# A local attention layer rewritten: P times x through a folded Wv Wo, P turned on VectorE, exponentials head by head

## The chip, the cores and the metric

The kernel runs on one core of one Trainium2 chip. The metric is the device time of one launch in microseconds (us). Engines: TensorE (PE, with its weight loads as PEld), VectorE (DVE), ScalarE (ACT), GpSimd (POOL) and SyncE (SP), which here only issues transfers. Each engine works through its own list in order; semaphores tie the lists together. All data is float32 except the masks.

## The reference, cut to what matters

A first attention (stage A, not changed) is followed by six layers. `x` is 4 sequences of 512 tokens of 128 features; 16 heads of 64, window 32.

```
for i in range(6):
    t = shift_tokens(x)                        # upper 64 features come from the token before
    q, k, v = split(t @ Wqkv[i])               # each 512 x 1024
    q, k = l2norm(q) * qs, l2norm(k) * ksc     # per head, then rotated by position
    for each window w of 32 queries:           # keys: its own 32 and the 32 before
        sim  = q_w @ k_w.T * 8, masked         # 32 x 64
        out_w = softmax(sim) @ v_w
    x = out @ Wo[i] + x
    h = layernorm(shift_tokens(x)) @ W1[i] + b1[i]
    x = (h_a * gelu(h_gate)) @ W2[i] + b2[i] + x
```

## The kernel before, in words

Stage B works through 6 layers x 4 sequences = 24 batches (`i`), each of four tiles of 128 tokens (`t`); `g = 4i + t` counts tiles. Every engine runs the same list of 96 slots and a few more that empty the pipeline. A slot holds the steps of several tiles: the projections of tile g, the turning of q and k of g-1, the scores of g-2, the products of g-3 and the output projection of g-4, with a piece of the FFN of batch i-2 in slots t=1, 2, 3. `live` leaves out what does not exist, `lagged` gives the tile behind.

In a slot, PE masks and multiplies the scores (`mask_scores`, `scores`, L1133 and L1144, 64x32 tiles of its array), projects q and k in four pieces of 512 columns (`project`, L1070) into two banks PJ that take turns, turns the rotated and normalized q and k (`turn_qk`, L1084) into two banks TR, turns P (`turn_p`, L1097), projects v (`project_v`, L1123), multiplies P by v (`product`, L1161), turns the result o (`turn_o`, L1109) and multiplies it by Wo (`project_o`, L1173). FFN: `turn_xn` L1182, `expand` L1193, `contract` L1202. `turn_x` (L1052) turns the next tile's x.

ACT squares each projection (L1292), copies turned q and k, P and o out of PSUM (L1305, L1311, L1327), copies v (L1321), takes the exponentials in place in two pieces of 128x512 (L1334), and does GELU, for which a function table is loaded before it and another behind it (L1362). DVE rotates (L1408), sums squares (L1417), makes the inverse norms in twelve small steps (L1430, L178 to L183), finds the row maximum and subtracts it (L1463, L1465), sums rows (L1473), scales o (L1483), gates (L1499) and adds the residuals. POOL adds the two halves of the rotation (L1558) and multiplies q and k by their inverse norms (L1567). SP moves v into a layout by windows (`vp`) by transfers from SBUF to SBUF, and the shifted y.

The order around the change is fixed by the order of calls in each engine's `slot` function.

Of the kernel before, what the change touches and what calls it, by code (L numbers as in the profile page):

```python
# [8 lines left out]
BF16 = mybir.dt.bfloat16  # L9
I32 = mybir.dt.int32  # L10
# [55 lines left out]
def window_masks():  # L66
# [5 lines left out]
    return np.where(np.stack([inner, first], 1), 0.0, NEG).astype(mybir.dt.np(BF16))  # L72


def build(nc, a, out):

    ctx = ExitStack()
    with ctx:
# [9 lines left out]
        masks = keep("masks", [P, 2, 2 * WIN], BF16)  # L88
# [99 lines left out]
RN_STEPS = 1 + RSQRT_STEPS  # L188
LN_STEPS = 4
# [760 lines left out]
def stage_b(nc, ctx, banks, a, out, x, ident, identb, masks, y, W, WF, tab, tab_base):  # L950

# [3 lines left out]
    def sem(name):  # L960
# [34 lines left out]
    qk_mm, v_mm, tr_mm, s_mm, pt_mm, o_mm, ot_mm, wo_mm, xn_mm, ga_mm, y2_mm, xt_mm = (
        sem(n + "_filled") for n in ("qk", "v", "qkT", "scores", "pT", "o", "oT", "wo", "xnT", "ffn", "y2", "xT"))

    sq_ev, tr_ev, v_ev, p_exp, pt_ev, ot_ev, xnd, xn_ev, ge_ev, xt_ev = (
        sem(n) for n in ("squared", "qkT_copied", "v_copied", "p_exp", "pT_copied", "oT_copied", "y_normed",
                         "hT_copied", "gelu", "xT_copied"))  # L1000
# [682 lines left out]
```

## Time and profile before

| | |
|---|---|
| median of 3 runs | 2200.41 us (2199.84 to 2203.24) |
| the profiled execution | 2204.84 us, its span 2203.1 us |
| PE busy | 2024.7 us (92%) |
| DVE busy | 1806.2 us (82%) |
| ACT busy | 1412.3 us (64%) |
| POOL busy | 1096.8 us (50%) |
| mean granted clock of PE | 0.979 of full |

The shares are means over stage A (about the first 400 us), the layers and the emptying of the pipeline (about the last 100 us). The layers are read from stretches in their middle. Matmuls overlap each other, so what one costs is read from its start and the start of what follows, not from its duration. A float32 multiplication has two records, a transpose one.

### The profile page before, as it was taken

Reading aid. Unit: us, or ns where it says so; the run is one execution under the profiler, and the core shown is the slowest. Engines: PE = TensorE matmul, PEld = TensorE weight load, DVE = VectorE, ACT = ScalarE, POOL = GpSimd, SP = SyncE. Lnnn points to the kernel's source line nnn. Section 1 sums busy time; section 2 is a strip of 40 time slices with the busy share of each in tenths; the row PEclk is TensorE's granted clock in tenths of the full one; section 3 lists DMA queues with packets and bytes.
Section 4 is the critical chain, followed back from the end, with each engine's and each line's share of the span. In section 5 each row is a group of like instructions: output and inputs, shape, how many; then the busy total and the mean of one; then the engine's idle time right before and its main releaser. Section 6 shows DMA issues by size and latency. Waiting matters only on the chain. (4 is left out here: it accounts for less than half of the span.)

```text
span 2203.1 us, 81865 instructions
## 1 busy us (share of the span) xinstructions
PE 2024.7 (92%) x33762; PEld 1350.7 (61%) x33762; DVE 1806.2 (82%) x4122; ACT 1412.3 (64%) x2941; POOL 1096.8 (50%) x1163
## 2 busy tenths in 40 slices
PE   5899998589999999999999999999999999999984
PEld 4555655356666666666666666666666666666662
DVE  4667776698888888888988888888988888898862
ACT  3766675255776667666766676666766676667663
POOL 0555554365555555555555555555555555555520
PEclk8999999799999999999999999999999999999997
DMA  4100000023222223322232222322223222222220
GB/s 131 60 1 1 1 1 1 1 57 100 75 75 64 63 61 108 74 62 62 58 114 73 68 62 66 109 70 70 59 65 111 61 68 65 62 73 62 67 74 24
DMA packets 116056, 136.80 MB, mean 62 GB/s; under 512 B 50388, under 2 KB 63064, under 8 KB 114920
## 3 DMA queue, kind: packets, MB, share of 16 engines
q1 hardware_dynamic: 113080, 129.31, 22.1%
q8 instruction: 270, 4.42, 0.9%
q10 hardware_dynamic: 2608, 2.26, 0.3%
q14 instruction: 98, 0.80, 0.1%
HBM read 23.87 MB, written 1.09 MB: 11 GB/s over the span
## 5 line engine op out<-in xcount | busy, mean ns | idle before, releaser
L1567 POOL TENSOR_TENSOR b_qk<-b_qk,b_rn 128x512 f32<-128x512 f32 x384 | 388.7, 1045 | 552.4 <-DVE b_rn L183 552.4
L1558 POOL TENSOR_TENSOR b_qk<-b_rot 128x512 f32<-128x512 f32 x384 | 487.0, 1277 | 243.1 <-DVE b_rot L1408 242.9
L1408 DVE TENSOR_TENSOR b_rot<-bank,tab 128x1024 f32<-128x1024 f32 x384 | 462.8, 1221 | 140.1 <-ACT b_sq L1292 136.5
L1070 PE MATMUL bank<-W,b_xT 128*128 128x512 f32 x768 | 411.3, 618 | 8.5 <-DVE b_rot L1408 7.1
L1292 ACT ACTIVATE b_sq<-bank 128x512 f32<-128x512 f32 x384 | 230.2, 600 | 224.2 <-PE bank L1070 222.5
L1084 PEld LDWEIGHTS bank<-ident,b_qk 128*128 128x128 f32 x1536 | 187.0, 142 | 170.9 <-issue 152.3
L1084 PE MATMUL bank<-ident,b_qk 128*128 128x128 f32 x1536 | 236.6, 277 | 9.3 <-POOL b_qk L1567 8.7
L641 POOL TENSOR_TENSOR pr<-pr,rinv 128x128 f32<-128x128 f32 (+3 forms) x256 | 175.0, 723 | 139.6 <-DVE rinv L864 139.6
L1417 DVE TENSOR_REDUCE b_ssq<-b_sq 128x16 f32<-128x1024 f32 x192 | 224.2, 1208 | 0.0
L1123 PE MATMUL bank<-W,b_xT 128*128 128x512 f32 x384 | 211.9, 634 | 12.5 <-DVE b_rot L1408 12.4
L1321 ACT ACTIVATE b_v<-bank 128x512 f32<-128x512 f32 x192 | 114.8, 598 | 152.2 <-PE bank L1123 152.2
L1144 PEld LDWEIGHTS bank<-b_kT,b_qT 64*32 64x32 f32 x12288 | 135.7, 105 | 119.9 <-issue 119.8
L1173 PE MATMUL bank<-W,b_oT 128*128 128x128 f32 x1536 | 207.0, 281 | 0.9 <-ACT b_oT L1327 0.9
L1173 PEld LDWEIGHTS bank<-W,b_oT 128*128 128x128 f32 x1536 | 185.9, 191 | 11.4 <-ACT b_oT L1327 1.1
L1362 ACT ACT_TABLE_LOAD x144 | 184.8, 1283 | 2.6
L796 ACT ACTIVATE pr<-pr,negm 128x256 f32<-128x256 f32 (+3 forms) x256 | 140.3, 551 | 66.4 <-DVE negm L840 66.4
L1161 PE MATMUL bank<-b_vp,b_pT 64*32 64x64 f32 x12288 | 167.4, 224 | 16.8 <-DVE b_gT L1499 13.6
L1144 PE MATMUL bank<-b_kT,b_qT 64*32 64x64 f32 x12288 | 167.6, 224 | 6.7 <-issue 6.7
L840 DVE CUSTOM_DVE_ANT_0 pr<-bank,bias,nsn 128x256 f32<-128x256 f32 (+3 forms) x256 | 125.5, 546 | 55.6 <-PE bank L677 55.6
L1161 PEld LDWEIGHTS bank<-b_vp,b_pT 64*32 64x32 f32 x12288 | 134.3, 105 | 56.3 <-DVE b_gT L1499 29.3
L1070 PEld LDWEIGHTS bank<-W,b_xT 128*128 128x128 f32 x768 | 122.1, 192 | 59.8 <-issue 33.3
L1193 PE MATMUL bank<-b_hT,WF 128*128 128x512 f32 (+1 forms) x288 | 142.6, 619 | 16.5 <-ACT b_hT L1355 12.5
(162 smaller groups left out, 3426.0 us busy)
## 6 DMA issues: line engine op xcount, KB each, us to landing
b_vp<-b_v SPq DMA_DIRECT2D x576, 128.0 KB
b_vp<-b_v SPq DMA_DIRECT2D x336, 64.0 KB
W<-in_L_ffn_Wqkv SPq DMA_DIRECT2D x6, 1536.0 KB, 8.1
bias<-bias_rows SPq DMA_DIRECT2D x4, 1024.0 KB, 9.6
W<-in_L_ffn_Wo SPq DMA_DIRECT2D x6, 512.0 KB, 7.9
b_xs<-y SPq DMA_DIRECT2D x24, 128.0 KB
b_xs<-y SPq DMA_DIRECT2D x24, 127.0 KB
WF<-b_next_WF SPq DMA_DIRECT2D x5, 537.0 KB, 4.0
```

What stands on the lines that cost most here:

```text
L1070: pe.matmul(PJ[j % 2][:, :], xT[:, t * P:(t + 1) * P], cols(W, i, WSZ, O_QKV + 512 * j, 512), start=True, stop=True).then_inc(qk_mm, 1)
L1084: last = pe.transpose(TR[j % 2][:, q * P:(q + 1) * P], qk[:, t % 2, j, q * P:(q + 1) * P], ident[:, :])
L1123: pe.matmul(PJ[j][:, :].rearrange("p (q d) -> p q d", d=DH), xT[:, t * P:(t + 1) * P], w[:, j], start=True, stop=True).then_inc(v_mm, 1)
L1144: last = pe.matmul(SC[e][rows, q * 2 * WIN:(q + 1) * 2 * WIN], qT[half, t % 2, q, rows], kT[half, q, at:at + 2 * WIN], start=False, stop=True,
L1161: last = pe.matmul(OB[e][rows, q * DH:(q + 1) * DH], pT[half, q, rows], vp[half, t % 2, w, q * DH:(q + 1) * DH], start=True, stop=True)
L1173: last = pe.matmul(TR[1][:, 0:P], oT[:, q, :], w[:, q * P:(q + 1) * P], start=q == 0, stop=q == PAIRS - 1)
L1292: act.activation(sq[:, j, :], PJ[j % 2][:, :], ACT.Square).then_inc(sq_ev, 1)
L1362: act.activation(one[:, 1 + kind:2 + kind], one[:, 0:1], ACT.Exp if kind else ACT.Gelu).then_inc(tables_in, 1)
L1408: dve.tensor_tensor(rot2[:, j % 2, :, :].rearrange("p k (h d) -> p k h d", d=DH), PJ[j % 2][:, :].rearrange("p (h d) -> p h d", d=DH).unsq ...
L1417: dve.tensor_reduce(ssq[:, t % 2, HEADS * part:HEADS * (part + 1)], sq[:, 2 * part:2 * part + 2, :].rearrange("p j (h d) -> p (j h) d", d=DH),
L1558: pool.tensor_tensor(halves(qk[:, t % 2, j, :]), halves(rot2[:, j % 2, 0, :]), halves(rot2[:, j % 2, 1, :])[:, :, ::-1, :], ALU.add).then_ ...
L1567: pool.tensor_tensor(half, half, scale, ALU.mult).then_inc(normd, 1)
```

## The change: what it does

- Attention output is computed as sum over heads of (P_h x)(Wv_h Wo_h). `turn_values` and `fold_values` make the 16 products Wv_h Wo_h of 128x128 (`vo`) once a layer, in four pieces. `turn_windows` and `copy_windows` put x with tokens on partitions, once as it is and once shifted by 32 (`xw`). `mix` multiplies them by P, four windows on four row groups of 32 rows, into all four banks of PJ and TR (`Z`); `copy_z` copies them out; `attend` multiplies by `vo`. project_v, product, turn_o, project_o, the copies of v and o, and SP's transfers of v are gone.
- P is turned by DVE in blocks of 32x32 (`turn_p`) and not by PE; its copy on ACT is gone. POOL multiplies P by the inverse sums first (`normalize_p`); DVE's scaling of o is gone.
- q is not normalized. ACT takes the exponentials straight from PSUM, head by head, 16 instructions of 128x64, with the inverse norm of q as scale and minus the maximum times that norm as bias. DVE's subtraction is gone, two small products come.
- DVE keeps three steps of the inverse norms; the Newton steps are four instructions each on POOL, twelve in all.
- The masks are added in eight pieces of 32x32 on the diagonal and beside it.
- FFN: each chunk's table loads stand around it, the third chunk and contract go to slots t=0 and t=1 of the next batch. FFN weights take turns in two buffers. `rot2` has four buffers.

```diff
-            def turn_p(i, t, j, fed): ...
-            def turn_o(i, t, j, fed): ...
-            def project_v(i, t, j, fed, before): ...
-            def product(i, t, pairs): ...
-            def project_o(i, t, pairs): ...
...
             def project(i, t, j):
+                wait(pe, rot, 4 * g + j - 1)
+                if j < 2:
+                    wait(pe, z_ev, NWIN * (g - 4) + j + 1)
...
+            def turn_windows(i, t):
+                pe.transpose(OB[1][:, P:2 * P], xT[:, WIN + t * P:WIN + (t + 1) * P], ident[:, :])
+                pe.transpose(OB[1][:, 2 * P:3 * P], xT[:, t * P:(t + 1) * P], ident[:, :]).then_inc(xw_mm, 1)
+            def mix(i, t):
+                g = NT * i + t
+                if live(i, t, -3):
+                    pe.wait_ge(rot, 4 * (g + 3) + 4)
+                if live(i, t, -2):
+                    pe.wait_ge(tr_ev, 4 * (g + 2) + 4)
+                pe.wait_ge(xw_ev, g + 1)
+                pe.wait_ge(ptd, g + 1)
+                for back in range(2):
+                    for w in range(NWIN):
+                        rows = slice(WIN * w, WIN * w + WIN)
+                        last = pe.matmul(Z[w][:, :].rearrange("p (h n) -> p h n", h=HEADS), xw[rows, t, back, :],
+                                         pT[rows, :, 1 - back, :], start=back == 0, stop=back == 1)
+                last.then_inc(z_mm, 1)
+            def attend(i, t, f, fold):
+                g = NT * i + t
+                wait(pe, z_ev, NWIN * (g + 1))
+                wait(pe, resid, g)
...
+                if f:
+                    pe.wait_ge(ge_ev, 3 * f[0] + f[1] + 1)
+                if fold:
+                    pe.wait_ge(vo_ev, NB * fold[0] + fold[1] + 1)
+                for h in range(HEADS):
+                    last = pe.matmul(OB[0][:, 0:P], zT[:, h, :], vo[:, (i // NB) % 2, h, :], start=h == 0,
+                                     stop=h == HEADS - 1)
+            def turn_values(layer, piece, g): ...       # 2 transposes of Wv
+            def fold_values(layer, piece): ...          # 4 products Wv_h Wo_h
...
+            def copy_z(i, t):
+                act.wait_ge(z_mm, NT * i + t + 1)
+                for w in range(NWIN):
+                    act.activation(zT[:, :, WIN * w:WIN * w + WIN], Z[w][:, :].rearrange("p (h n) -> p h n", h=HEADS),
+                                   ACT.Copy).then_inc(z_ev, 1)
             def exponentials(i, t, e):
-                row = pr[:, t % 2, :, e, :]
-                act.activation(row, row, ACT.Exp).then_inc(p_exp, 1)
+                for q in range(PAIRS):
+                    h = 2 * q + e
+                    last = act.activation(pr[:, t % 2, q, e, :], SC[e][:, 2 * WIN * q:2 * WIN * (q + 1)], ACT.Exp,
+                                          bias=nb[:, e, q:q + 1], scale=rn[:, t, h:h + 1])
+                last.then_inc(p_exp, 1)
...
+            def turn_p(i, t):
+                dve.wait_ge(pnd, g + 1)
+                wait(dve, z_mm, g)
+                dve.transpose(pT[:, :, :, :].rearrange("p h b n -> p (h b n)"),
+                              pr[:, t % 2, :, :, :].rearrange("p q e k -> p (q e k)")).then_inc(ptd, 1)
...
+            def newton(i, t):                           # POOL, after DVE's seeds
+                for k in range(NEWTON):
+                    pool.tensor_tensor(t1, root, root, ALU.mult).then_inc(newt, 1)
+                    pool.wait_ge(newt, at + POOL_NEWTON * k + 1)
...
+            def normalize_p(i, t):
+                pool.wait_ge(invd, NT * i + t + 1)
+                p = pr[:, t % 2, :, :, :].rearrange("p q e k -> p (q e) k")
+                pool.tensor_tensor(p, p, rinv[:, :].unsqueeze(2).broadcast_to([P, HEADS, 2 * WIN]),
+                                   ALU.mult).then_inc(pnd, 1)
```

PE's list before, from the end of a slot into the next, in the middle of a layer (L1097 turns P, L1123 projects v, L1109 turns o, L1161 is the product, L1173 the output projection, L1052 turns x, L1133 masks, L1144 scores, L1070 projects q and k):

```order
L1097 MATMUL bank<-ident,b_pr 128x128 x4
L1123 MATMUL bank<-W,b_xT 128x512
L1109 MATMUL bank<-ident,b_o 128x128 x4
L1161 MATMUL bank<-b_vp,b_pT 32x64 x32
L1173 MATMUL bank<-W,b_oT 128x128 x4
L1052 MATMUL bank<-ident,b_yc 128x128
L1173 MATMUL bank<-W,b_oT 128x128 x4
L1133 MATMUL bank<-masks,identb 128x512 x2
L1144 MATMUL bank<-b_kT,b_qT 32x64 x32
L1070 MATMUL bank<-W,b_xT 128x512
L1144 MATMUL bank<-b_kT,b_qT 32x64 x32
L1084 MATMUL bank<-ident,b_qk 128x128 x4
```

PE's list in the changed kernel at the same place (L1154 attend, L1065 turns x, L1069 and L1070 turn the windows of x, L1138 mix, L1109 masks, L1120 scores, L1082 projects q and k, L1095 turns them):

```order
L1154 MATMUL bank<-b_vo,b_zT 128x128 x16
L1065 MATMUL bank<-ident,b_yc 128x128
L1069 MATMUL bank<-ident,b_xT 128x128
L1070 MATMUL bank<-ident,b_xT 128x128
L1138 MATMUL bank<-b_pT,b_xw 128x512 x8
L1109 MATMUL bank<-masks,identb 32x512 x8
L1120 MATMUL bank<-b_kT,b_qT 32x64 x32
L1082 MATMUL bank<-W,b_xT 128x512
L1120 MATMUL bank<-b_kT,b_qT 32x64 x32
L1095 MATMUL bank<-ident,b_qk 128x128 x4
L1082 MATMUL bank<-W,b_xT 128x512
L1095 MATMUL bank<-ident,b_qk 128x128 x4
```

The slot now ends with mix into the banks that the next slot's first projection and transposes write.

ACT's list before, from the last turned k of a slot to the next slot's first square (L1292 squares, L1305 copies q or k, L1311 P, L1321 v, L1327 o, L1285 and L1286 x, L1362 loads a table, L1334 exponentials):

```order
L1292 ACTIVATE b_sq<-bank 128x512
L1305 ACTIVATE b_kT<-bank 128x4x128
L1311 ACTIVATE b_pT<-bank 128x512
L1321 ACTIVATE b_v<-bank 128x512
L1311 ACTIVATE b_pT<-bank 128x512
L1327 ACTIVATE b_oT<-bank 128x512
L1321 ACTIVATE b_v<-bank 128x512
L1327 ACTIVATE b_oT<-bank 128x512
L1285 ACTIVATE b_xT<-bank 64x128
L1286 ACTIVATE b_xT<-bank 64x128
L1362 ACT_TABLE_LOAD
L1362 ACTIVATE b_one<-b_one 1x1
```

ACT's list in the changed kernel at the same place (L1278 squares, L1291 copies q or k, L1314 GELU, L1353 loads a table, L1306 exponentials, L1263 and L1264 copy x, L1271 its windows, L1297 Z):

```order
L1314 ACTIVATE b_gel<-bank,b_WF_odd 128x512
L1278 ACTIVATE b_sq<-bank 128x512
L1291 ACTIVATE b_kT<-bank 128x4x128
L1353 ACT_TABLE_LOAD
L1353 ACTIVATE b_one<-b_one 1x1
L1306 ACTIVATE b_pr<-bank,b_nb,b_rn 128x64 x16
L1263 ACTIVATE b_xT<-bank 64x128
L1264 ACTIVATE b_xT<-bank 64x128
L1271 ACTIVATE b_xw<-bank 128x256
L1297 ACTIVATE b_zT<-bank 128x16x32 x4
L1278 ACTIVATE b_sq<-bank 128x512
L1291 ACTIVATE b_qT<-bank 128x512
```

The copies of x and of Z, for which PE's next slot waits, stand behind the sixteen exponentials.

## Rows read from the trace of the kernel before

**Rows 1.** Busy time by engine, one stretch: start:end us, us, then each engine.
```profile
1284.00:1568.00 284.00, 273.31 (x5187) 184.73 (x5187) 251.25 (x500) 193.70 (x366) 152.36 (x148) 1.00 0.28 75
```

**Rows 2.** Order of time on PE, one slot: start us, us, line, tile, count.
```profile
1301.80 0.59 PE L1133 MATMUL bank<-masks,identb 128*128 128x512 bf16 x2
1302.33 0.86 PE L1144 MATMUL bank<-b_kT,b_qT 64*32 64x64 f32 x64
1303.11 1.12 PE L1070 MATMUL bank<-W,b_xT 128*128 128x512 f32 x2
1304.17 0.86 PE L1144 MATMUL bank<-b_kT,b_qT 64*32 64x64 f32 x64
1304.96 0.66 PE L1084 MATMUL bank<-ident,b_qk 128*128 128x128 f32 x4
1305.45 1.02 PE L1070 MATMUL bank<-W,b_xT 128*128 128x512 f32 x2
1306.31 0.60 PE L1084 MATMUL bank<-ident,b_qk 128*128 128x128 f32 x4
1306.75 1.88 PE L1193 MATMUL bank<-b_hT,WF 128*85 128x512 f32 x4
1308.46 1.02 PE L1070 MATMUL bank<-W,b_xT 128*128 128x512 f32 x2
...
1311.06 0.60 PE L1097 MATMUL bank<-ident,b_pr 128*128 128x128 f32 x4
...
1313.63 0.86 PE L1161 MATMUL bank<-b_vp,b_pT 64*32 64x64 f32 x64 [0.20 <-DVE b_gT L1499]
...
1316.71 1.16 PE L1173 MATMUL bank<-W,b_oT 128*128 128x128 f32 x8
...
1318.71 2.86 PE L1202 MATMUL bank<-WF,b_gT 128*128 128x128 f32 x24
1321.41 0.60 PE L1133 MATMUL bank<-masks,identb 128*128 128x512 bf16 x2
```

**Rows 3.** The same view, four slots later.
```profile
1393.30 0.60 PE L1133 MATMUL bank<-masks,identb 128*128 128x512 bf16 x2
```

**Rows 4.** Grouped by form, PE: xcount, busy us, mean ns, idle before.
```profile
L1161 PE MATMUL bank<-b_vp,b_pT 64*32 64x64 f32 x12288 | 167.4, 224 | 16.8 <-DVE b_gT L1499 13.6 <-issue 1.8 <-DMA b_vp<-b_v 1.1
...
L677 PE MATMUL bank<-kT_a,qT_a 64*128 64x512 f32 x128 | 36.1, 641 | 0.0
```

**Rows 5.** Grouped by form, DVE.
```profile
L1408 DVE TENSOR_TENSOR b_rot<-bank,tab 128x1024 f32<-128x1024 f32 x384 | 462.8, 1221 | 140.1 <-ACT b_sq L1292 136.5 <-POOL b_qk L1558 0.2
...
L1465 DVE TENSOR_TENSOR b_pr<-bank,b_mx 128x512 f32<-128x512 f32 x192 | 132.7, 691 | 6.6
...
L182 DVE SCALAR_TENSOR_TENSOR b_nt<-b_nt,b_ssq 128x32 f32<-128x32 f32 x222 | 42.6, 192 | 7.6
```

**Rows 6.** Grouped by form, POOL.
```profile
L1558 POOL TENSOR_TENSOR b_qk<-b_rot 128x512 f32<-128x512 f32 x384 | 487.0, 1277 | 243.1 <-DVE b_rot L1408 242.9
...
L1567 POOL TENSOR_TENSOR b_qk<-b_qk,b_rn 128x512 f32<-128x512 f32 x384 | 388.7, 1045 | 552.4 <-DVE b_rn L183 552.4
...
L641 POOL TENSOR_TENSOR pr<-pr,rinv 128x128 f32<-128x128 f32 x64 | 25.7, 402 | 139.6 <-DVE rinv L864 139.6
```

**Rows 7.** Order of time on ACT, a square and the copy behind it.
```profile
1326.12 0.60 ACT L1292 ACTIVATE b_sq<-bank 128x512 f32<-128x512 f32 x1 [0.26 <-PE bank L1070]
1326.62 0.59 ACT L1305 ACTIVATE b_qT<-bank 128x512 f32<-128x512 f32 x1
```

**Rows 8.** The same view at the end: layernorm, then a table load.
```profile
2174.67 1.65 ACT L1347 ACTIVATE b_xn<-b_xs,b_nmean,b_rn 128x128 f32<-128x128 f32 x4 [15.21 <-DVE b_nmean L1439]
2176.33 1.28 ACT L1362 ACT_TABLE_LOAD   x1
2177.63 0.20 ACT L1362 ACTIVATE b_one<-b_one 1x1 f32<-1x1 f32 x1
```

**Rows 9.** Grouped by form, ACT.
```profile
L1305 ACT ACTIVATE b_qT<-bank 128x512 f32<-128x512 f32 x192 | 115.4, 601 | 37.8 <-PE bank L1084 37.8
...
L1347 ACT ACTIVATE b_xn<-b_xs,b_nmean,b_rn 128x128 f32<-128x128 f32 x96 | 39.6, 483 | 46.0 <-DVE b_nmean L1439 46.0
...
L1355 ACT ACTIVATE b_hT<-bank,WF 128x512 f32<-128x512 f32 x24 | 18.5, 772 | 0.0
```

More of the change, by code:

```diff
@@ L990, in stage_b @@
     mv = sb("mv", [P, NT, 2])
+    minus = sb("minus", [P, NT])
     nmean = sb("nmean", [P, NT])
     one = sb("one", [1, 3])
[L995 to L1000, printed above, removed]
@@ new lines, in turn_values, with fold_values @@
+            def turn_values(layer, piece, g):
+                n = NB * layer + piece
+                wait(pe, wa_ld, attn_ready(layer))
+                wait(pe, resid, g - 4)
+                wait(pe, vo_ev, n)
+                for k in range(2):
+                    c = O_QKV + 2 * INNER + (2 * piece + k) * P
+                    last = pe.transpose(OB[0][:, k * P:(k + 1) * P], cols(W, NB * layer, WSZ, c, P), ident[:, :])
+                last.then_inc(fw_mm, 1)
+            def fold_values(layer, piece):
+                pe.wait_ge(fw_ev, NB * layer + piece + 1)
+                for k in range(2):
+                    wo = cols(W, NB * layer, WSZ, O_WO + (2 * piece + k) * P, P)
+                    for e in range(2):
+                        last = pe.matmul(OB[0][:, (2 * k + e) * P:(2 * k + e + 1) * P], wvT[:, k, e, :], wo,
+                                         start=True, stop=True)
+                last.then_inc(fm_mm, 1)
@@ L1264, in slot @@
[L1264 to L1274 removed]
+                    if t == 1 and j == 1 and live(i - 3):
+                        contract(i - 3, g)
@@ new lines, in slot @@
+                    if f and j == expand_after(f[1]):
+                        expand(*f, g)
+                    if fold and j == 1:
+                        turn_values(*fold, g)
+                    if fold and j == 2:
+                        fold_values(*fold)
+                if live(i, t, 4):
+                    attend(*lagged(i, t, 4), f, fold)
+                if f:
+                    pe.wait_ge(gtd, 3 * f[0] + f[1] + 1)
+                if t == 1:
+                    wait(pe, yd, i - 2)
@@ L1276, in _ @@
+                if live(i):
+                    wait(pe, xw_ev, g)
+                    if live(i, t, -1):
+                        turn_x(*lagged(i, t, -1))
+                    turn_windows(i, t)
+                if live(i, t, 3):
+                    mix(*lagged(i, t, 3))
             pipeline(slot)
```

529 lines of the change are left out of this document (221 added, 308 removed).

## The prediction

> **What bounds the kernel now.** I read the page's busy shares first, then the busy time of a steady stretch, then the order of time on TensorE (PE) and ScalarE (ACT) in one tile's slot, and last the grouped durations. In a stretch of 284 us in the middle of the layers PE is busy for 273.3 us at the full granted clock (1.00 of 2.4 GHz), VectorE (DVE) 251.3, ACT 193.7, GpSimd (POOL) 152.4 [rows 1]. So PE is the bound. A batch (four tile slots) takes 1393.30 - 1321.41 = 71.9 us [rows 2, 3], or 17.97 us a slot; PE is busy for 273.3 / 284 of that, 17.3 us. What stands below is worked out from where one piece of PE work starts and the next starts, since durations overlap.
>
> **PE, part by part.** [rows 2] give the steps: masks 0.53, each half of the scores 0.8, a projection 0.86 (1.06 behind the scores), four transposes 0.44 to 0.49, expand 1.71, contract 2.70. What the change replaces is all from 1311.06 to 1318.71 except turn_x (a transpose, 0.11): 7.5 us, of which about 0.3 is a wait for the gate, so 7.2: transposes of P and of o, the v projection, product and project_o. The masks leave with it: 7.7. What comes:
> - attend: 16 multiplications of the form of project_o's 8. Those 8 take from 1316.71 to 1318.71 less turn_x, 1.9 us; so 3.8.
> - turn_windows: two transposes, 0.22.
> - masks in 8 pieces of 32x32: half as much streaming if they run side by side as the scores do; 0.4, bounds 0.2 and 1.7 (8 x 0.21, one after the other).
> - mix: 8 multiplications of 32 rows by 512 columns. One alone streams as long as a projection, 0.86, so one after the other 6.9, all four row groups at once 1.7. Stage A's scores work on two row groups: 128 records of 512 columns in 36.1 us, 0.28 each, where half a projection is 0.43 [rows 4]. So row groups do run side by side. And 64 records of the scores take 0.79 us, 12 ns each, where 64 of 512 columns of such a record would take 54 alone: over four of the eight tile positions at once [rows 2]. I take 2.0; bounds 1.7 and 6.9.
> - the fold of Wv and Wo: 2 transposes and 4 multiplications, 1.2, once a batch for 20 batches of 24, 0.25 a slot.
> Sum 6.7 for 7.7: PE falls by 1.0, to about 16.3 us a slot. If PE stayed the bound, the run would lose some 100 us. It does not stay it, by what follows.
>
> On mix the Trainium skill ("TensorE: Matmul & The Clock Gate", Part 3) has a measured speed-up of 3.07 for four row tiles with K=32 and N=512, which would make mix 2.2 us. Its page "TensorEngine Tiling (Array Packing)", Key Properties, also says that changing the tiling mode drains the engine, which speaks against a kernel that adds two more modes; the row agrees that a change costs something (1.06 against 0.86), but the number of changes in a slot falls, and neither would move the sum by more than 0.2 us.
>
> **DVE.** Gone: the subtraction of the row maximum (2 x 0.69), the scaling of o (the same size, twice), nine Newton instructions (9 x 0.22 with their gaps) [rows 5]; together 4.8. New: the transpose of P, 128x1024; the nearest row of that size is 1.22 [rows 5]; I take 1.2, bounds 0.6 and 2.4. Two small products for the exponent bias, 2 x 0.2. DVE falls by about 3.2 a slot from 15.9. The Trainium skill ("Vector Engine (DVE) Microarchitecture Reference", 3.8) states one element per cycle and lane for the transpose; no run of before shows one.
>
> **POOL.** Gone: two of four normalizations (2 x 1.05). New: P times the inverse sums, 128x1024, at the slope of the two rows (0.40 at 128, 1.05 at 512) 1.9; twelve small steps on 128x32, by the same line 0.24 each, with a gap 0.3, so 3.6; bounds 0.2 and 0.6 a step. Sum: 4 x 1.28 + 2 x 1.05 + 1.9 + 3.6 + 0.3 = 13.0 [rows 6]. Under 17.6, so what counts is when normalize_k is done.
>
> **ACT is the new bound.** Gone are six copies (P, v, o) and two exponentials of 128x512. A copy of 128x512 lasts 0.60, and behind another instruction the next starts after 0.50 [rows 7]. New: four copies of Z (0.5 apart), one of 128x256 (0.38), and 16 exponentials of 128x64 with bias and scale read from memory. With both operands 128x512 takes 0.77 against 0.60 [rows 9]; 128x128 takes 0.48, four of them 1.65, so they start 0.39 apart [rows 8, 9]. 64 elements less is 0.05 (the slope from 0.48 to 0.77 over 384 elements is 0.75 ns each): 0.43 long, 0.34 apart; I take 0.325, since they read PSUM as the copies do. Sixteen: 5.2 us, where two of 128x512, one overlapping the other, took about 1.1. Bounds: 0.22 apart (no operand cost) is 3.6; 0.42 (no overlap) is 6.8.
>
> I follow one slot (t=3) from the start of Z's first copy, time 0. Copies of Z to 2.1. PE may project only when the first is out, 0.6 to 1.7; scores B to 2.5; transposes to 3.0; project 1 to 3.8; transposes to 4.3; expand to 6.0; project 2 to 6.9; transposes 7.3; project 3 to 8.2; transposes 8.6. ACT: square 2.0, copy 3.2, square 4.0, copy 4.5 to 5.1, table 1.28 and its little activation to 6.6 [rows 8], square 7.0, copy 7.5, GELU 8.0 to 8.7, square 8.6, copy 9.1, table 9.7 to 11.2, exponentials to 16.4, x copies to 16.9, window copy to 17.2. The next copy of Z starts at 17.15. Meanwhile DVE ends its rotations at 10.5, its second maximum, bias product and gate at 12.1, turn_p at 13.3; PE ends attend at 12.5 and mix at 15.4, so Z is ready 1.7 us before ACT is. Of ACT's 17.15 only 1.25 is waiting.
> Slot t=0 is the same. t=2 has the layernorm transposes and copy_xn (0.77) and its table load behind project 2: 17.9. t=1 has contract, the copies of the fold (0.7 and 0.6, the first late, since contract is ahead of it on PE) and the layernorm (1.65), but no table: 18.1; there turn_p ends at 15.7 and mix at 17.7, just in time, which makes PE late by 0.3 in the slot behind (t=2). Sum 17.15 + 17.15 + 18.2 + 18.1 = 70.6 a batch, 17.65 a slot, against 17.97. I add 0.1 a slot for hand-overs that such a walk counts as free: PE in the old slot has small gaps of that kind, as the 0.20 in front of product [rows 2]. Gain 0.22 x 96 = 21 us.
>
> Newton on POOL: the seeds are ready at about 16.3; newton 3.6 and one normalization 1.1 end at 3.8 of the next slot, needed at 6.9: hidden. The lag of FFN's third chunk into the slot behind and 12 POOL steps for nine on DVE in the last batch lengthen the emptying of the pipeline by 1 to 3 us. SyncE loses 912 transfers of v; PE's product waited for them 1.1 us in all [rows 4], gain 0. Profiled execution of before: 2204.8 (span 2203.1), so after 2204.8 - 21 + 2 = 2186 by itself; the median of the runs stands 4.4 under the profiled one: about 2180.
>
> **Rivals.**
> - Mix is less than four wide. A float32 multiplication is two records on one row group; if the second blocks the queue, only two run at once: mix 3.9, mix ends at 17.3 in t=3 and 19.6 in t=1, a batch becomes 73.6 and the run 2204.8 + 96 x 0.45 = about 2245. Not side by side at all (6.9) it is about 83 a batch, some 2480. It decides from about 2.6 us, where t=1 is over. For it: nothing in the trace runs a 32-row tile over all 128 columns. Against: the two rows above.
> - The exponentials do not overlap: 0.42 apart, 1.5 us more a slot, all on ACT: 19.2 a slot, 2204.8 + 118 = about 2320. For it: no row shows two instructions with memory operands that read PSUM back to back. Against: the four of [rows 8] and the copies of [rows 7].
> - POOL's small steps cost 0.6 with their waits: newton 7.2, normalize_k reaches PE 3 us late in t=2 and 0.6 in others: 1.2 a slot, about 2300. No row shows an operation chained to itself on POOL.
> - ACT is cheaper than I count (0.22 apart, 1.6 a slot less): then PE binds at 16.3 plus the waits at the slot's seam, 16.7: 2204.8 - 122 = about 2080.
>
> **How the numbers follow.** Forecast, a little faster: 0.46, its own range 2145 to 2215. Mix 0.17, exponentials 0.09, POOL 0.11, cheap ACT 0.11, and 0.06 for a seam of several of these that comes out slower. From no change a measurement of this kernel can tell about 0.2%, 4 us. Of the forecast 0.42 is under 2196, 0.03 within 4 us of the old time and 0.01 over it; of the mix and the mixed cases 0.03 more fall at or just under the old time (0.01 faster, 0.02 within). With cheap ACT that is faster 0.54, within 0.05, slower 0.41. The range takes in cheap ACT and the slower rivals but the serial mix: 2075 to 2325.
>
> **What would show it.** In the profile after: ACT busiest, some 16 us a slot, exponentials about 0.42 long and 0.33 apart; PE near 16 us a slot with gaps in front of the masks or the first projection, released by ACT (p_exp, copies of Z); mix near 2.0 us a slot; POOL's small steps near 0.25 each; DVE's transpose 1.2. PE waiting for normalize_k, or a mix over 2.6 us, or PE at 95% busy, would make it wrong.

## The result and the profile after

The changed kernel takes 2149.55 us (median of 4 runs, 2142.54 to 2152.22), the one before 2201.51 (4 runs). The ratio is 0.9759, 95% interval 0.9734 to 0.9784: 2.4% faster, where 1% had been forecast (2180 us). The sign and the range hold, the size is more than twice the forecast one. The profiled execution took 2152.22 us, its span is 2150.4. Differences below are ratios times 2203.

Busy time in a steady stretch of the changed kernel: start:end us, us, then PE, PEld, DVE, ACT, POOL with their instructions, PE's granted clock (share of 2.4 GHz), DMA share, GB/s.

```profile
1000.00:1280.00 280.00, 257.78 (x3576) 174.30 (x3576) 226.53 (x329) 244.57 (x588) 195.03 (x328) 1.00 0.05 15
```

Against [rows 1] ACT rises from 68% to 87%, POOL from 54% to 70%, DVE falls from 88% to 81%, PE from 96% to 92%. ACT is still not the busiest by this row, since durations overlap less there than on PE. What sets the slot is in the order of time. ACT, one slot t=3 of the changed kernel, from one first copy of Z to the next: start us, us, line, tile, count, and in brackets the wait before it.

```profile
1296.20 2.06 ACT L1297 ACTIVATE b_zT<-bank 128x512 f32<-128x512 f32 x4
1298.11 0.64 ACT L1278 ACTIVATE b_sq<-bank 128x512 f32<-128x512 f32 x1
1299.44 0.60 ACT L1291 ACTIVATE b_qT<-bank 128x512 f32<-128x512 f32 x1 [0.69 <-PE bank L1095]
1300.30 0.60 ACT L1278 ACTIVATE b_sq<-bank 128x512 f32<-128x512 f32 x1 [0.26 <-PE bank L1082]
...
1301.40 1.28 ACT L1353 ACT_TABLE_LOAD   x1
...
1303.31 0.60 ACT L1278 ACTIVATE b_sq<-bank 128x512 f32<-128x512 f32 x1 [0.41 <-PE bank L1082]
...
1305.95 1.28 ACT L1353 ACT_TABLE_LOAD   x1
...
1307.36 4.74 ACT L1306 ACTIVATE b_pr<-bank,b_nb,b_rn 128x64 f32<-128x64 f32 x16
1311.99 0.25 ACT L1263 ACTIVATE b_xT<-bank 64x128 f32<-64x128 f32 x1
...
1312.83 1.57 ACT L1297 ACTIVATE b_zT<-bank 128x512 f32<-128x512 f32 x3
```

The slot is 1312.83 - 1296.20 = 16.63 us, and ACT waits in it for 1.36 us (1.25 forecast). The sixteen exponentials occupy 1311.99 - 1307.36 = 4.63 us, 0.29 apart, where the forecast had 5.2. PE in the same slot, where [rows 2] had 17.97 us:

```profile
1295.61 0.41 PE L1109 MATMUL bank<-masks,identb 32*32 32x512 bf16 x8 [0.78 <-ACT b_pr L1306]
1295.95 0.86 PE L1120 MATMUL bank<-b_kT,b_qT 64*32 64x64 f32 x64
...
1305.11 3.81 PE L1154 MATMUL bank<-b_vo,b_zT 128*128 128x128 f32 x32
1309.33 0.33 PE L1065 MATMUL bank<-ident,b_yc 128*128 128x128 f32 x1 [0.41 <-DVE b_gT L1489]
...
1310.58 2.00 PE L1138 MATMUL bank<-b_pT,b_xw 32*128 32x512 f32 x16 [0.69 <-DVE b_pT L1474]
1312.50 0.41 PE L1109 MATMUL bank<-masks,identb 32*32 32x512 bf16 x8
```

Mix starts at 1310.58 and the masks behind it at 1312.50: 1.92 us (2.0 forecast). Masks 0.34 (0.4), attend 3.8 (3.8). Mix ends only 0.33 before ACT copies Z, where the forecast's walk had 1.7. PE waits for DVE's gate and turned P: a second ring of waits (DVE, PE, then ACT's copies of Z) that stands right behind ACT's list. The grouped rows of the changed kernel: xcount, busy us, mean ns, idle before.

```profile
L1306 ACT ACTIVATE b_pr<-bank,b_nb,b_rn 128x64 f32<-128x64 f32 x1536 | 461.0, 405 | 5.9 <-DVE b_nb L1458 5.3
...
L1458 DVE SCALAR_TENSOR_TENSOR b_nb<-b_mx,b_rn 128x8 f32<-128x8 f32 x192 | 159.8, 832 | 6.6
L1474 DVE STREAM_TRANSPOSE b_pT<-b_pr 128x1024 f32<-128x1024 f32 x96 | 118.0, 1229 | 0.2 <-POOL b_pr L1581 0.2
...
L1581 POOL TENSOR_TENSOR b_pr<-b_pr,b_rinv 128x1024 f32<-128x1024 f32 x96 | 182.7, 1903 | 6.5 <-DVE b_rinv L1467 6.5
L1560 POOL TENSOR_TENSOR b_nt<-b_rn 128x32 f32<-128x32 f32 x222 | 53.3, 240 | 284.1 <-DVE b_rn L1430 272.5
```

The transpose (1.23 for 1.2), the product of P (1.90 for 1.9) and POOL's steps (0.24 for 0.24) answer to the forecast from [rows 5, 6]. Two do not: the exponentials' spacing, and the small bias product of DVE, 0.83 us where 0.2 was taken.

Slots measured from first copy of Z to first copy of Z, mean over 20 or 21 slots of each kind from slot 12 on, against the walk with its 0.1 for hand-overs:

| slot | forecast | measured |
|---|---|---|
| t=0 | 17.25 | 16.74 |
| t=1 | 18.2 | 18.35 (18.1 to 19.3, 16.85 in the last layer, which has no fold) |
| t=2 | 18.3 | 17.70 |
| t=3 | 17.25 | 16.78 |
| batch | 71.0 | 69.6 |

In a slot t=1 ACT waits for the fold's turned weights, which stand behind contract on PE. PE and then ACT there:

```profile
1317.26 2.84 PE L1208 MATMUL bank<-WF,b_gT 128*128 128x128 f32 x24
1319.94 0.38 PE L1166 MATMUL bank<-ident,W 128*128 128x128 f32 x2
...
1324.55 3.81 PE L1154 MATMUL bank<-b_vo,b_zT 128*128 128x128 f32 x32 [0.74 <-ACT b_vo L1346]
```

```profile
1320.36 0.77 ACT L1339 ACTIVATE b_wvT<-bank 64x256 f32<-64x256 f32 x2 [2.25 <-PE bank L1166]
```

### The profile page after: what moved, and what is told of

It is laid out like the page before. It is cut to its first block and busy times, and to the rows that moved or that the text cites. A ratio compares the mean times of both kernels' runs of the same rounds, so it can differ in the third digit from the quotient of the medians.

```text
span 2150.4 us, 61371 instructions
## 1 busy us (share of the span) xinstructions
PE 1909.9 (89%) x23634; PEld 1273.0 (59%) x23634; DVE 1640.3 (76%) x3047; ACT 1712.7 (80%) x4261; POOL 1359.6 (63%) x2268
## 5 line engine op out<-in xcount | busy, mean ns | idle before, releaser
L1306 ACT ACTIVATE b_pr<-bank,b_nb,b_rn 128x64 f32<-128x64 f32 x1536 | 461.0, 405 | 5.9 <-DVE b_nb L1458 5.3
L1082 PE MATMUL bank<-W,b_xT 128*128 128x512 f32 x768 | 406.0, 611 | 10.1 <-DVE b_rot L1400 2.2
L1154 PE MATMUL bank<-b_vo,b_zT 128*128 128x128 f32 x3072 | 366.3, 278 | 52.7 <-ACT b_gel L1314 35.1
L1154 PEld LDWEIGHTS bank<-b_vo,b_zT 128*128 128x128 f32 x3072 | 351.9, 192 | 72.2 <-issue 72.2
L1560 POOL TENSOR_TENSOR b_nt<-b_rn 128x32 f32<-128x32 f32 (+2 forms) x294 | 70.8, 241 | 442.7 <-DVE b_rn L1430 427.3
L1278 ACT ACTIVATE b_sq<-bank 128x512 f32<-128x512 f32 x384 | 232.3, 605 | 72.7 <-PE bank L1082 67.9
L1095 PEld LDWEIGHTS bank<-ident,b_qk 128*128 128x128 f32 x1536 | 185.1, 141 | 170.3 <-issue 136.3
L1095 PE MATMUL bank<-ident,b_qk 128*128 128x128 f32 x1536 | 235.3, 276 | 8.8 <-POOL b_qk L1576 8.4
L1138 PE MATMUL bank<-b_pT,b_xw 32*128 32x512 f32 x1536 | 194.2, 619 | 44.0 <-DVE b_pT L1474 43.9
L1297 ACT ACTIVATE b_zT<-bank 128x512 f32<-128x512 f32 x384 | 198.0, 607 | 17.7 <-PE bank L1138 17.3
L1576 POOL TENSOR_TENSOR b_qk<-b_qk,b_rn 128x512 f32<-128x512 f32 x192 | 196.4, 1044 | 5.8
L1120 PEld LDWEIGHTS bank<-b_kT,b_qT 64*32 64x32 f32 x12288 | 134.8, 106 | 98.7 <-issue 98.6
L1581 POOL TENSOR_TENSOR b_pr<-b_pr,b_rinv 128x1024 f32<-128x1024 f32 x96 | 182.7, 1903 | 6.5 <-DVE b_rinv L1467 6.5
L1120 PE MATMUL bank<-b_kT,b_qT 64*32 64x64 f32 x12288 | 167.4, 225 | 2.7 <-issue 2.5
L1458 DVE SCALAR_TENSOR_TENSOR b_nb<-b_mx,b_rn 128x8 f32<-128x8 f32 x192 | 159.8, 832 | 6.6
```

The lines of the kernel that those rows point to most:

```text
L1082: pe.matmul(PJ[j % 2][:, :], xT[:, WIN + t * P:WIN + (t + 1) * P], cols(W, i, WSZ, O_QKV + 512 * j, 512), start=True, stop=True).then_inc( ...
L1095: last = pe.transpose(TR[j % 2][:, q * P:(q + 1) * P], qk[:, t % 2, j, q * P:(q + 1) * P], ident[:, :])
L1120: last = pe.matmul(SC[e][rows, q * 2 * WIN:(q + 1) * 2 * WIN], qT[half, t % 2, q, rows], kT[half, q, at:at + 2 * WIN], start=False, stop=True,
L1138: last = pe.matmul(Z[w][:, :].rearrange("p (h n) -> p h n", h=HEADS), xw[rows, t, back, :], pT[rows, :, 1 - back, :], start=back == 0, sto ...
L1154: last = pe.matmul(OB[0][:, 0:P], zT[:, h, :], vo[:, (i // NB) % 2, h, :], start=h == 0, stop=h == HEADS - 1)
L1278: act.activation(sq[:, j, :], PJ[j % 2][:, :], ACT.Square).then_inc(sq_ev, 1)
```

## The experiments

Each ran beside the kernel before on the same chip. Unless an edit says otherwise it is made in the changed kernel.

| label | edit | ratio to before, 95% | against the changed kernel |
|---|---|---|---|
| a_act | one more ACT copy a slot | 0.9878 (0.9845 to 0.9911) | +26 us |
| a_pe | four more transposes a slot on PE | 0.9804 (0.9775 to 0.9833) | +10 |
| b_pe | the same, in the kernel before | 1.0124 (1.0096 to 1.0153) | +27 on before |
| a_exp2 | two exponentials of 128x512 | 0.9569 (0.9540 to 0.9598) | -42 |
| a_imm | sixteen, no operands | 0.9565 (0.9550 to 0.9581) | -43 |
| a_dvexp_order | DVE subtracts and scales | 0.9950 (0.9931 to 0.9969) | +42 |
| a_serial | mix on one row group | 1.4134 (1.4096 to 1.4172) | +964 |
| a_newt | Newton steps on DVE | 0.9805 (0.9789 to 0.9821) | +10 |
| a_nofold | fold once | 0.9591 (0.9572 to 0.9610) | -37 |
| a_nb | bias product, one operand | 0.9792 (0.9778 to 0.9807) | +7 |
| a_red | bias by a reduction | 0.9650 (0.9631 to 0.9670) | -24 |
| a_order | part of a_t1 | 0.9728 (0.9708 to 0.9748) | -7 |
| a_t1 | slots t=1 reordered | 0.9640 (0.9625 to 0.9654) | -26 |
| a_t1x | a_t1, x copied by DVE | 0.9722 (0.9704 to 0.9740) | -8 |

The changed kernel's own ratio is known to 5.5 us each way, so the differences in the last column are known to 6 to 9 us. The -7 of a_order is within that, the 7 to 10 of a_nb, a_t1x, a_pe and a_newt barely outside. For these the slots, read from the traces, say more than the total.

### What sets the slot: a_act, a_pe, b_pe

a_act adds `act.activation(spare[:, 1, :], spare[:, 0, :], Copy)` (128x512) behind the exponentials. a_pe and b_pe add `for q in range(4): pe.transpose(bank, ident, ident)` in front of attend and project_o.

> The changed kernel with one more ACT copy of 128x512 in each of the 96 slots, behind the exponentials and ahead of the copies of x. Theory A (ACT's own list is what ends last in a slot, with PE and DVE waiting for it): a copy behind another instruction takes about 0.5 us, so +0.5 x 96 = +48 us, about 2198. Theory B (PE still sets the slot, it is 89% busy): nothing, or under +10. Theory C (a ring through all engines sets it: mix on PE, first projection, ACT's squares, DVE's rotations and bias product, turn_p, mix again; ACT has only about 0.2 us to spare beside it): +0.3 to +0.5 a slot, 30 to 48 us.

> The changed kernel with four more transposes of 128x128 on PE in each slot, ahead of attend (0.44 us of PE work, 42 us in all). Theory B (PE sets the slot): +42 us, about 2191. Theories A and C: PE waits there anyway, 0.4 us for the gate and 0.7 for the turned P in three of four slots, so 0 to +10; only the slot t=1, where mix has no such wait, may pass on 0.3.

> The kernel before with four more transposes on PE in each slot, ahead of project_o. If PE was the bound there, as the prediction held: +0.44 x 96 = +42 us, about 2243. If the waits at DVE's rotations were the bound: under +15.

Half a microsecond on ACT costs 26 us: the slots t=0, t=2 and t=3 are 17.14, 18.21, 17.17 in the mean, each 0.4 to 0.5 longer, and t=1 is unchanged (18.34). 0.44 us on PE costs 27 us in the kernel before, of 42 if PE bound it everywhere, and 10 in the changed one. In the changed one no kind of slot moves by more than 0.2 us (16.87, 18.51, 17.68, 16.79). So the bound moved from PE to ACT in three slots of four. Two expectations were missed in size: a_act gained less than the 30 to 48 us of theories A and C, since a slot t=1 takes the copy in for nothing, and b_pe lies between its two cases. a_act also lands at 2178 us, close to the forecast: with half a microsecond more on ACT, about what the forecast had too much in the exponentials, the kernel takes the forecast time, and its batch is 70.8 us where the forecast had 71.0. That t=1 fits too (18.34 for 18.2) is luck, as worked out further down.

### The exponentials: a_exp2, a_imm, a_dvexp_order

```diff
-                for q in range(PAIRS):              # a_exp2
-                    last = act.activation(pr[:, t % 2, q, e, :], SC[e][...], ACT.Exp, bias=nb[...], scale=rn[...])
+                last = act.activation(pr[:, t % 2, :, e, :], SC[e][...], ACT.Exp, scale=0.01)
...
-                                          bias=nb[:, e, q:q + 1], scale=rn[:, t, h:h + 1])     # a_imm
+                                          scale=0.01)
```

In a_dvexp_order DVE subtracts the maximum in PSUM and multiplies by the norm of q into `pr`, ACT takes two exponentials of 128x512, and P is turned ahead of the second maximum in all slots; all of the computation stays.

> The changed kernel with two exponentials of 128x512 and a constant scale instead of sixteen of 128x64 with scale and bias from memory (the query norm and the maximum are left out of the exponent). ACT has 3.6 us less a slot. Theory A: the slot falls until PE's sum of about 16.7 us binds, some -0.7 x 90 = -60 us, about 2085. Theory C: the ring does not hold the exponentials, and beside it ACT had only 0.2 us of its own, so -20 us at most, 2130 to 2150.

> The changed kernel, but the 16 exponentials of a tile take a fixed scale of 0.01 and no bias instead of two operands read from SBUF. It leaves out the norm of q and the row maximum. The question: are they 0.29 us apart (as measured in the changed kernel) because there are sixteen, or because each reads two operands. Theory (operands): 0.22 to 0.27 long and 0.16 to 0.22 apart, 1.1 to 2.1 us less on ACT in each slot; since PE is the next bound (two wide exponentials gave 67.7 us a batch) the run ends between the changed kernel's time and that one: 25 to 40 us faster than the changed kernel, about 2110 to 2125. Rival (count): they stay 0.27 to 0.29 apart and the time within 5 us of the changed kernel's.

> The order of a_order (with P turned ahead of the second maximum in all slots), and the exponentials as two instructions of 128x512 on ACT again, for which DVE subtracts the maximum and multiplies by the query norm, in PSUM and from it (2 x 2 x 0.69 us in place of two bias products of 0.83). ACT loses 3.6 us a slot as in the run with two exponentials, DVE gains 1.1. Theory A and what that run showed (-42 us with ACT relieved): -42 from the exponentials and -25 from the order, about 2090. Rival D (DVE's chain from the last rotation to the exponentials and to the turned P is on the ring, and the 1.1 us falls on it): -42 + 0.7 x 96 - 25 = 0, about 2150.

The exponentials of a_imm, grouped:

```profile
L1306 ACT ACTIVATE b_pr<-bank 128x64 f32<-128x64 f32 x1536 | 188.5, 247 | 33.9 <-DVE b_nb L1458 33.2
```

```profile
1286.60 1.99 ACT L1306 ACTIVATE b_pr<-bank 128x64 f32<-128x64 f32 x16
...
1291.53 2.06 ACT L1297 ACTIVATE b_zT<-bank 128x512 f32<-128x512 f32 x4 [1.69 <-PE bank L1138]
```

Without operands sixteen take 1.99 us. Their starts in the trace are 0.10 apart, with one break of 0.23 between the halves, less than expected; with operands they are 0.29 apart. So the operands cost 0.19 of spacing each time, and 4.74 - 1.99 = 2.7 us a slot. Both kernels (a_exp2 and a_imm) end at the same time with the same slots (16.56, 18.20, 17.08, 15.89 and 16.55, 18.20, 17.09, 15.88), though the wide ones cost ACT less still: ACT now waits for mix (1.69 us in the slot shown), and PE with the chain through DVE is the bound. In t=1 only 0.15 goes, so exponentials do not bind there. The 2108 us of a_exp2 lie between the two theories it was to part (2085, and 2130 to 2150): ACT's list binds, but not for long. a_dvexp_order missed its expectation (2090 or 2150, measured 2193): DVE is put on the path by 2 x 2 operations of 0.69 (240.5 us of 280 busy), and ACT waits 222.9 us in all for its product:

```profile
L1305 ACT ACTIVATE b_pr<-b_pr 128x512 f32<-128x512 f32 x192 | 119.8, 624 | 222.9 <-DVE b_pr L1460 222.9
```

So in this order the norm and the maximum cost more on DVE than the 2.7 us on ACT. Not shown is how much of the 42 us is the order: P turned ahead of the second maximum puts 1.23 us in front of the second half of the exponentials in every slot, and that was not tried apart.

### Mix: a_serial

All eight multiplications take rows 0 to 31 (`xw[0:WIN, ...]`, `pT[0:WIN, ...]`).

> The changed kernel with all eight multiplications of mix on the first row group (each reads the first 32 partitions, so three of four windows are computed from the wrong rows). If the row groups are what makes mix take 1.93 us: the same streams one after the other take 8 x 0.86 = 6.9 us, and the slot grows by 6.9 - 1.93 less ACT's spare time of about 0.2: +4.8 x 96 = 460 us, about 2600. If mix was short for another reason (records of 32 rows stream faster): no change in its 1.9 us.

PE around mix in a_serial, then a stretch of it:

```profile
1197.25 9.15 PE L1138 MATMUL bank<-b_pT,b_xw 32*128 32x512 f32 x16
1206.34 0.62 PE L1109 MATMUL bank<-masks,identb 32*32 32x512 bf16 x8
...
1208.01 2.07 PE L1082 MATMUL bank<-W,b_xT 128*128 128x512 f32 x2
```

```profile
1180.00:1215.00 35.00, 33.59 (x372) 18.80 (x372) 15.93 (x20) 21.09 (x46) 13.38 (x21) 0.78 0.00 1
```

Eight in a row take 9.1 us against 1.92 side by side. The granted clock fell to 0.78 in the mean of the stretch, between its two levels (2.4 and 1.2 GHz). The two parts of this mix, before and behind the fall:

```profile
1197.25:1202.21 4.96, 4.96 (x13) 2.27 (x13) 3.51 (x8) 2.76 (x10) 2.17 (x9) 1.00 0.00 0
1202.21:1206.34 4.13, 4.13 (x7) 1.07 (x6) 0.00 (x0) 0.00 (x0) 3.82 (x7) 0.50 0.00 0
```

At full clock it would have taken 4.96 + 4.13 / 2 = 7.0, and eight times the 0.86 of a projection are 6.9. Behind it the clock is still low, so that a projection lasts 2.07 and not 1.10. So this run, 3117 us where 2600 was expected, overstates the price of a serial mix; that the tiles run side by side is shown by both numbers, 3.6 times by 6.9 / 1.92.

### POOL and DVE: a_newt, a_nb, a_red

a_newt puts the steps back on DVE, three instructions each. The other two replace the bias product:

```diff
-                dve.scalar_tensor_tensor(nb[:, e, :], mx[:, e, :], -1.0, scale, ALU.mult, ALU.mult)
+                dve.tensor_scalar(nb[:, e, :], mx[:, e, :], -0.01, None, ALU.mult)         # a_nb
+                dve.tensor_reduce(nb[:, e, :], zb[:, :].unsqueeze(2), AX, ALU.max)         # a_red
```

> The changed kernel with the Newton steps back on DVE, three instructions a step and nine in all, and none on POOL. DVE's work grows by 9 x 0.22 = 2.0 us a slot at the end of its list, POOL's falls by 3.9. Theory A or C: DVE has 3 us a slot to spare, most of it ahead of the rotations, but the row sums and the first rotation of the next slot stand right behind the seeds, with 0.5 us to spare there: +1 to +1.5 a slot in the worst case, +100; against it the bias products wait less for POOL. I expect between -10 and +60 us. If Newton on POOL was what kept DVE off the chain: over +60; if the move did nothing: within 10.

> The changed kernel, but the product for the exponents' bias takes one operand from SBUF and a fixed factor, where it took two. It leaves out the norm of q in the bias. In the changed kernel this instruction of 128x8 lasts 0.17 to 1.6 us (median 0.82) and ends when the instruction that POOL has in hand ends. Theory (VectorE's instruction with two SBUF operands waits for POOL's): it now lasts under 0.25 us always, and the run is 8 to 20 us faster than the changed kernel, most in the slots t=1. Rival (it waits for what it reads, or for something else on VectorE): its durations stay spread up to 1.6 us and the time is the same within 4 us. Third case: the durations fall, but the time does not move, since the chain through it is not the last.

> The changed kernel, but the small product for the exponents' bias is a reduction with one SBUF input (a maximum over one element of a tile of zeros). It leaves out the bias. With two SBUF operands the product of 128x8 took 0.17 to 1.7 us, as a tensor-scalar form with one operand 0.17 to 1.9: both end when POOL's instruction in hand ends. VectorE's large reductions from SBUF (128x1024) last the same with POOL at work or not. Theory (it depends on the form of VectorE's instruction, and a reduction does not wait for POOL): it lasts under 0.25 us always; ScalarE's list stays the bound in slots t=0 and t=3 (16.6 us), the slots t=1 and t=2 lose up to 0.6 each: 5 to 25 us faster than the changed kernel. Rival (any small instruction from SBUF to SBUF waits, or what it waits for is the semaphore of the Newton steps): spread up to 1.6 us as before, same time within 4 us.

In a_newt t=2 grows from 17.70 to 18.31, and the others by at most 0.16: 10 us. DVE's nine steps stand ahead of the row sums and the first rotation of the next slot, and PE's third projection waits for that rotation, 18.5 us in all where it waited 2.2. PE's and DVE's grouped rows in a_newt:

```profile
L1082 PE MATMUL bank<-W,b_xT 128*128 128x512 f32 x768 | 408.3, 614 | 27.8 <-DVE b_rot L1400 18.5 <-ACT b_xT L1264 1.5
L1469 DVE SCALAR_TENSOR_TENSOR b_nb<-b_mx,b_rn 128x8 f32<-128x8 f32 x192 | 142.4, 741 | 6.6
```

In the changed kernel DVE's product ends when POOL's instruction ends, DVE and then POOL:

```profile
1302.79 0.90 DVE L1458 SCALAR_TENSOR_TENSOR b_nb<-b_mx,b_rn 128x8 f32<-128x8 f32 x1
...
1307.34 1.28 DVE L1458 SCALAR_TENSOR_TENSOR b_nb<-b_mx,b_rn 128x8 f32<-128x8 f32 x1
```

```profile
1301.76 1.90 POOL L1581 TENSOR_TENSOR b_pr<-b_pr,b_rinv 128x1024 f32<-128x1024 f32 x1
1303.62 4.97 POOL L1547 TENSOR_TENSOR b_qk<-b_rot 128x512 f32<-128x512 f32 x4
```

1302.79 + 0.90 is 1303.69, and POOL's ends at 1303.66; 1307.34 + 1.28 is 1308.62, and POOL's fourth ends at 1308.59. Of the 192 products 190 end within 0.06 us of the end of the instruction that POOL had in hand. The same row in a_nb and in a_red:

```profile
L1458 DVE TENSOR_SCALAR b_nb<-b_mx 128x8 f32<-128x8 f32 x192 | 179.6, 935 | 6.6
```

```profile
L1458 DVE TENSOR_REDUCE b_nb<-b_zb 128x8 f32<-128x8 f32 x192 | 31.0, 161 | 6.6
```

With one operand in the tensor-scalar form it waits as well (0.17 to 1.9 us), so the theory as I had put it, two SBUF operands, falls. As a reduction it never waits, though POOL is at work at the start of 191 of the 192, and the run gains 24 us: 0.58 a slot in t=1 (12 us), and most of the rest in the first five slots, before the FFN sets in, which take 69.9 us together where the changed kernel has 77.9. The Trainium skill ("SBUF — State Buffer", section "SBUF: two separate sides") says that GpSimd and VectorE share a pair of ports under an exclusive lock for a whole instruction, and that VectorE wants it in a 2-port mode, or with two SBUF inputs against a GpSimd instruction that reads SBUF, as POOL's here do. By that rule the product would wait, the tensor-scalar form too if it runs in a 2-port mode (no trace here shows the mode), and the reduction not: the three runs agree, with 0.83, 0.94 and 0.16 us.

### The slot t=1: a_nofold, a_order, a_t1, a_t1x

a_nofold: `fold_at` gives pieces for the first layer only, attend reads `vo[:, 0, h, :]`. a_t1:

```diff
+                    if fold and j == 1:                  # PE: ahead of contract, not behind
+                        turn_values(*fold, g)
                     if t == 1 and j == 1 and live(i - 3):
                         contract(i - 3, g)
...
                     row_max(*lagged(i, t, 2), 0)         # DVE
+                if t == 1 and live(i - 3):
+                    add_ffn(i - 3)
...
                     rotate(i, t, 2)
+                if live(i, t, 3) and t == 1:
+                    turn_p(*lagged(i, t, 3))
...
                     rotate(i, t, 3)
```

a_order has PE's part and, on DVE, P turned between the fourth rotation and the second maximum. a_t1x moves `copy_x` and `copy_windows` from ACT to DVE, behind turn_p, on top of a_t1.

> The changed kernel, but Wv Wo is folded once, for the first layer, and all layers use that product. It leaves out the five later folds. It measures what the fold costs, which the forecast put at 0.25 us a slot on PE. Theory (the fold makes the slots t=1 long, since ACT waits for its products behind contract): the slots t=1 become as in the last layer of the changed kernel, 16.9 us instead of 18.1 to 18.9, for 20 of them: 25 to 38 us faster than the changed kernel. Rival (the slots t=1 are long by the layernorm and contract, which stay): under 12 us faster.

> The changed kernel with two pieces of order altered in the slots t=1: PE turns the values ahead of contract, not behind it, and DVE turns P ahead of the second row maximum. In the profile of the changed kernel ACT waits 2.25 us there for the turned values while it has the copy of them and the layernorm (2.4 us) still to do, and ten or so of the slots wait 0.6 us more for the turned P. If that wait is on the ring: the values are copied during contract and the slot t=1 falls from 18.1 to 18.9 us to about 16.7; 20 batches fold, so -1.5 x 20 = -30 us, about 2120. If contract's 2.7 us on PE is what counts in this slot (PE is the bound of t=1): under -10 us.

> The changed kernel, all of its work, with another order in the slots t=1: PE turns the pieces of Wv ahead of contract and not behind it, so that ACT can copy them early; VectorE adds the FFN's output right behind the first row maximum and turns P between its third and fourth rotation and not at the end. Theory (the long slot t=1 comes from ACT waiting behind contract and from P turned late): the slot goes from 18.1 to 18.9 down to about 17.1, 1.0 to 1.5 us in 20 to 23 slots: 20 to 30 us faster than the changed kernel, about 2120 to 2130. Rival (PE's own sum with contract and the fold holds the slot): at most 10 us faster, as with P turned earlier alone (7 us).

> The kernel with the reordered slots t=1 (ratio 0.964, some 2126 us), and in it VectorE, not ScalarE, copies x (2 of 64x128) and its windows (128x256) out of PSUM, behind the turned P. All of the computation stays. 1.0 us a slot leaves ScalarE. Theory (a chain VectorE - PE stands right behind ScalarE's list: mix ends 0.3 us before the copies of Z start in the slots that ScalarE sets): only 0.3 a slot comes back, 15 to 30 us, about 2100 to 2110, and ScalarE now waits for mix at the start of each slot. Rival 1 (ScalarE's list was the bound by itself): 1.0 x 90, about 2035 to 2050. Rival 2 (VectorE's copies push its square sums, and with them the Newton steps and normalize_k, into the path): no gain or slower, 2120 to 2150.

Without the later folds t=1 is 16.59 in the mean, 1.76 less, and 21 times that is the 37 us. The forecast had counted 1.2 a batch for the fold on PE and thought most of ACT's part hidden; through ACT's wait behind contract it is all on the path, and more. a_order gives 7 us in the total and 0.44 a slot in t=1 (17.91): ACT's wait for the turned weights goes (0.3 us in all, 40.8 in the changed kernel), but the second half of the exponentials now waits for its bias, in this slot of a_order

```profile
1248.75 2.48 ACT L1306 ACTIVATE b_pr<-bank,b_nb,b_rn 128x64 f32<-128x64 f32 x8
1251.65 2.48 ACT L1306 ACTIVATE b_pr<-bank,b_nb,b_rn 128x64 f32<-128x64 f32 x8 [0.42 <-DVE b_nb L1458]
```

23.4 us in all (5.3 in the changed kernel). a_t1 turns P one rotation earlier, which leaves the second maximum on time: t=1 is 17.11 in the mean, as expected, and ACT finds its weights ready:

```profile
1235.77 0.76 ACT L1339 ACTIVATE b_wvT<-bank 64x256 f32<-64x256 f32 x2
```

a_t1 has all of the computation and takes 2126.52 us (2123.98 to 2127.75): it beats both kernels, the changed one by 1.2%. a_t1x came out as its rival 2 had it (VectorE's copies push its square sums, and with them normalize_k, into the path): t=3 is no better (16.80), t=1 and t=2 are 17.73 and 18.05 where a_t1 has 17.11 and 17.55. DVE now waits for PE in front of the copies, its square sums and POOL's normalized k come late, and PE waits for those 18.6 us where it waited 8.3. From a_t1x, DVE in a slot t=1 and PE's grouped row:

```profile
1257.64 0.28 DVE L1481 COPY b_xT<-bank 64x128 f32<-64x128 f32 x1 [1.04 <-PE bank L1070]
```

```profile
L1095 PE MATMUL bank<-ident,b_qk 128*128 128x128 f32 x1536 | 238.5, 278 | 20.1 <-POOL b_qk L1578 18.6 <-issue 1.2
```

A microsecond taken from the bound is lost where the list that takes it over stands in the ring behind it.

## Why the prediction was right or wrong

- PE was the bound before and is not after: right (b_pe, a_pe). PE's terms, mix side by side above all, came within 0.1 us of what was measured (a_serial for the rival). DVE's transpose, POOL's product and POOL's steps: right.
- ACT's list sets the slots t=0, t=2 and t=3: right (a_act).
- The step that failed is a size, not the mechanism: the price of the sixteen exponentials in ACT's list, which is their spacing. "0.43 long, 0.34 apart; I take 0.325" was 0.405 long and 0.29 apart; [rows 8, 9] are of a source in SBUF with 128 elements. That is 5.2 - 4.63 = 0.57 us in each slot that ACT binds, three of four: 0.57 x 72 = 41 us, twice the gain that was forecast. Why PSUM sources of 64 elements stand closer than the rows' slope gives was not tried. The rival "cheap ACT" lay on the right side, but at 0.22, where the mechanism (operands that cost nothing) is false: without operands it would have been 0.10.
- The 0.1 a slot for hand-overs was about right. The walk with 4.63 and without it gives 16.58 in t=0 and t=3 and 17.63 in t=2; measured are 16.74, 16.78 and 17.70.
- The slot t=1 came out near its forecast (18.35 for 18.2) by luck: two errors cancel. With the measured exponentials the walk would give 17.6. The 0.7 that it lacks is the second ring. The walk saw that the copy of the fold is "late, since contract is ahead of it", but let the rest of ACT's list catch up, and it took 0.2 for a bias product that lasts 0.83. The nearest row, a Newton step of 128x32 (L182, 0.192 in [rows 5]), was taken while POOL waited for just those steps (L1567, 552.4 us of waiting in [rows 6]). Without that product's waits t=1 is 0.58 shorter (a_red), with the fold's transposes and P turned earlier 1.24 (a_t1); the two overlap, so they do not add up. The same lateness shows in t=3, where the walk had DVE end its second maximum, bias product and gate at 12.1, and PE gets the gate at 1309.33 - 1296.20 = 13.1.
- Added up: 41 us less, 0.15 x 24 = 4 more in t=1 and (0.06 + 0.10 - 0.03) x 24 = 3 more in the others, so 34 less than the 2186 us forecast for the profiled execution: 2152, and it took 2152.2. Two errors of 5 us cancel in that: the pipeline's emptying got 3 us shorter (108 us from slot 95 to the end, before 111) where the forecast had it 2 longer, and the old batch is 71.7 us in the mean of slots 12 to 95 where the one that was read had 71.9.
- "Z is ready 1.7 us before ACT is": wrong, 0.33. This cost nothing by itself in t=0 and t=3, but it is why a_imm gains 43 us (0.2 in a slot t=0, 0.6 in t=2, 0.9 in t=3, and ACT then waits for mix in all of them) and not 2.7 x 72 = 194. Together with PE's waits for normalized k it is also the likely reason why a_t1x gains nothing; there the two were not tried apart.
- "Newton on POOL: hidden": right in time, and worth 10 us (a_newt), though POOL's busy share rose from 54% to 70%. The waits of DVE's bias product are not its price: with the steps off POOL that product still lasts 0.74 us. In the changed kernel POOL has one of its additions (95 times) or its product of P (66 times) in hand when the bias product starts.

Both a_nb and a_red keep the waits of the bias product for the maximum and for the Newton steps. They only read other data, so no dropped dependence is in their times. Open: why the first five slots, without FFN, give 8 of the 24 us of a_red.

## What to carry to other kernels

When a change moves the bound to an engine whose slot is a list of many small instructions, their spacing decides: 0.035 us an instruction was here an error of 41 us, twice the forecast gain. Measure spacing for the exact operands and source, or give the forecast both ends. Walk the second ring too, since the gain ends near where it stands: here 0.33 us behind the first, and 2.7 us taken from ACT gave back 0.2 to 0.9 a slot. And put a small elementwise VectorE instruction in the path of another engine only where GpSimd has nothing long in hand, or in a form that does not wait for it.

## What the runs showed of the hardware

- A DVE product of 128x8 between SBUF tiles lasts 0.17 us or until POOL's running instruction ends, up to 1.9 us with two operands and with one (tensor-scalar; means 0.83 and 0.94); a reduction of that size 0.16 always, the transpose of 128x1024 (1.23) and two square sums (2.30) last the same with POOL at work or idle.
- Two SBUF operands (scale and bias) add 0.16 us to the duration of a 128x64 activation (0.405 against 0.247, means of 1536) and 0.19 to its spacing (0.29 against 0.10).
- With eight multiplications in a row on a single group of 32 rows (a_serial) the granted clock fell from 1.00 to 0.50 in the midst of them, 0.78 in the mean of 35 us; side by side on four groups (the changed kernel, 1000 to 1280 us) it was 1.00.
